# Attention and FFN gate rows: a TensorE product per batch element in place of one early product, a DRAM round trip and broadcast loads

**Profile.** How to read it: one execution, slowest core, us unless ns; L and a number is a source line. 1 busy time by engine, 2 the same in 40 slices (tenths; PEclk the granted TensorE clock), 3 DMA queues, 4 the chain that set the end, 5 groups by cost and what they waited for, 6 DMA issues and landing times.

```text
span 1138.8 us, 18621 instructions
## 1 busy us (share of the span) xinstructions
PE 1062.7 (93%) x6936; PEld 724.2 (64%) x6936; DVE 714.5 (63%) x1069; ACT 625.7 (55%) x979; POOL 377.9 (33%) x314
## 2 busy tenths in 40 slices
PE   5759999999998889999999999999999999989968
PEld 2127877787865434666666576666667666647768
DVE  1256877676577787656666756766666666664242
ACT  0126777767565666645646646555564664564431
POOL 0014457455540742213312412331422242232243
PEclk9968999999998999999999999999999999999989
DMA  9991111100311432311311221121131122100000
GB/s 338 411 268 62 38 38 38 38 19 19 112 40 54 155 88 71 94 38 48 117 52 38 85 73 55 68 77 39 48 124 44 45 90 73 48 10 2 19 10 20
DMA packets 50137, 88.36 MB, mean 78 GB/s; under 512 B 9144, under 2 KB 21432, under 8 KB 47808
## 3 DMA queue, kind: packets, MB, share of 16 engines
q1 hardware_dynamic: 45568, 82.97, 22.3%
q10 hardware_dynamic: 4480, 4.20, 1.5%
HBM read 63.79 MB, written 23.09 MB: 76 GB/s over the span
## 4 chain that ended last, share of the span: by engine, by line
PE 66%; DVE 3%; ACT 3%; issue 3%; POOL 1%; POOLq 0%; ACTq 0%; DVEq 0%
PE fill_pair L81 13%; PE bank L1303 11%; PE fill_pair L82 10%; PE fill_pair L83 10%; PE score_pair L1291 8%; PE score_pair L1272 5%; PE bank L1311 2%; ACT probs L1550 1%; PE score_pair L81 1%; PE score_pair L83 1%; PE score_pair L82 1%; DVE act_t_lo L1720 1%; PE bank L1333 1%; DVE maxes L1694 1%; PE bank L419 1%
## 5 line engine op out<-in xcount | busy, mean ns | idle before, releaser
L1694 DVE TENSOR_REDUCE maxes<-score_pair 128x2 f32<-128x1024 f32 x238 | 291.6, 1226 | 195.2 <-PE score_pair L1272 194.3
L1550 ACT ACTIVATE probs<-score_pair 128x1024 f32<-128x1024 f32 x250 | 255.4, 1023 | 201.3 <-PE score_pair L1291 201.2
L1859 POOL TENSOR_TENSOR hid_lo<-full_c,hid_hi 128x512 fp32r<-128x512 f32 x64 | 83.3, 1301 | 266.9 <-ACT hid_hi L1573 266.9
L81 PE MATMUL fill_pair<-act_t_hi,wt_hi 128*128 128x256 f32 x512 | 156.9, 306 | 1.4 <-DVE act_t_hi L1671 1.4
L82 PE MATMUL fill_pair<-act_t_lo,wt_hi 128*128 128x256 f32 x512 | 145.3, 284 | 0.0
L83 PE MATMUL fill_pair<-act_t_hi,wt_lo 128*128 128x256 f32 x512 | 145.0, 283 | 0.0
L1303 PE MATMUL bank<-probs,v 128*32 128x512 f32 x1024 | 137.3, 608 | 0.3 <-ACT probs L1550 0.2
L81 PEld LDWEIGHTS fill_pair<-act_t_hi,wt_hi 128*128 128x128 f32 x512 | 98.1, 192 | 59.8 <-issue 57.2
L1291 PE MATMUL score_pair<-stack_q,stack_k 49*128 49x512 f32 x500 | 124.4, 494 | 6.4 <-ACT probs L1550 6.2
L81 PE MATMUL score_pair<-up_hi,h_hi 128*128 128x512 f32 x256 | 105.9, 414 | 2.2 <-POOL h_lo L884 2.2
L83 PE MATMUL score_pair<-up_hi,h_lo 128*128 128x512 f32 x256 | 101.2, 395 | 0.0
(11 more groups left out here) (184 smaller groups left out, 2012.2 us busy)
## 6 DMA issues: line engine op xcount, KB each, us to landing
qk_scratch<-split SPq DMA_DIRECT2D x32, 512.0 KB, 2.8
stack_q<-qk_scratch SPq DMA_DIRECT2D x192, 64.0 KB, 2.2
stack_k<-qk_scratch SPq DMA_DIRECT2D x192, 64.0 KB, 2.2
stage<-wdd_t SPq DMA_DIRECT2D x8, 1024.0 KB, 8.9
stage<-wdu_t SPq DMA_DIRECT2D x8, 1024.0 KB, 11.8
xt<-x_t SPq DMA_DIRECT2D x8, 512.0 KB, 3.9
xres<-x SPq DMA_DIRECT2D x8, 512.0 KB, 5.1
wt_raw<-pieces SPq DMA_DIRECT2D x8, 512.0 KB, 4.4
```

Of the source, the lines that this page charges most:

```text
L81: pe.matmul(out, left[0], right[0], start=start, stop=False)
L1550: act.activation(probs[:, t % 2, 2 * jj:2 * jj + 2, :], pair[:, :, :], ACT.Exp, scale=DH ** -0.5).then_inc(exp_ready, 1)
L1694: dve.tensor_reduce(out[:, :, 4 * jj + t], pair[:, :, :], axis=AX.X, op=ALU.max).then_inc(max_ready, 1)
L1859: pool.tensor_tensor(out, value, hi, ALU.subtract)\
```

**Timings so far.**

| quantity | value |
|---|---|
| median of 3 runs | 1138.99 us (1138.63 to 1140.72) |
| the profiled execution's own time / its span | 1140.72 us / 1138.8 us |
| TensorE (PE) busy | 1062.7 us, 93% |
| VectorE (DVE) busy | 714.5 us, 63% |
| ScalarE (ACT) busy | 625.7 us, 55% |
| GpSimd (POOL) busy | 377.9 us, 33% |
| PE on the chain that ended last | 66% |

**Reference program.**

```python
# x: (8, 512, 256), t: (8, 64), alpha_w: (256, 64)
a_alpha = (t @ attn_alpha_w.T)[:, None, :]
x = x + a_alpha * _attention(_ada_rmsnorm(x, t, attn_gamma_w, attn_beta_w), W_q, W_k, W_v, W_o)
f_alpha = (t @ ffn_alpha_w.T)[:, None, :]
return x + f_alpha * _swiglu(_ada_rmsnorm(x, t, ffn_gamma_w, ffn_beta_w), gate_w, hidden_w, out_w, out_b)
```

**Change tried.** The prologue's product, its copy to SBUF, the store to DRAM and the eight broadcast loads go. The two alpha weight matrices (64 x 512 fp32) are loaded to SBUF once. In each leaving body VectorE copies one column of the conditioning (64 x 1) in step 0; in step 5, between the transposition of the maxima and the first half of the output projection, TensorE multiplies that column, broadcast over 128 columns, by the weights (an fp32 product, 64 x 128 by 64 x 512) into `M[1]`; ScalarE copies the bank to `alpha`. `alpha` has one buffer in place of two. The second half of the output projection uses `M[1]` next. GpSimd's `bias_row` now waits for ScalarE's copy in step 5.

```diff
@@
                                       kind="Internal").ap()
-        k.alpha_rows = nc.dram_tensor("alpha_rows", (NB, 2 * D), F32, kind="Internal").ap()
         transformer(k, adapter_and_mlp(k))
@@
         k.junk = sb("abs_junk", [P, 512], BF16, early)
-        k.alpha_sums = sb("alpha_sums", [NB, 2 * D], F32, early)
     with ExitStack() as mlp:
@@
     k.out_bias = sb("out_bias", [P, D], F32)
-    k.alpha = sb("alpha", [P, 2, 2, D], F32)
+    k.alpha_w = sb("alpha_w", [H, 2 * D], F32)
+    k.alpha = sb("alpha", [P, 2, D], F32)
     k.junk_t = sb("junk", [P, D], BF16)
...
     k.inverse = sb("inverse", [P, TT, 4], F32)
+    k.cond_b = sb("cond_b", [H, 1], F32)
@@
     cond_in = s("cond_in")
-    alpha_mm, alpha_evac, alpha_out = s("alpha_mm"), s("alpha_evac"), s("alpha_out")
     chunk_in = [s(f"chunk_in{i}") for i in range(SLOTS)]
@@
             sp.dma_start(stage[:, c % SLOTS, :], src).then_inc(chunk_in[c % SLOTS], DMA)
-        sp.wait_ge(alpha_evac, 1)
-        sp.dma_start(k.alpha_rows, k.alpha_sums[:, :])\
-          .then_inc(alpha_out, DMA)
         load_x(1)
@@
             pe.wait_ge(wl_ready, b * 2 + 2)
-            if b == 0:
-                pe.wait_ge(alpha_evac, 1)
             for half, f in enumerate((F1, F0)):
@@
-        def alpha_rows():
-
-            pe.matmul(F1[0:NB, :], k.cond[:, :],
-                      cw[:, W_AALPHA:W_FALPHA + 1, :].rearrange("h a d -> h (a d)"),
-                      start=True, stop=True).then_inc(alpha_mm, 1)
-
         def total():
@@
                 condition_row(2 * (c - 2) + 1)
-            if c == 6:
-                alpha_rows()
@@
                 base_weights()
-                dve.wait_ge(alpha_mm, 1)
-                dve.tensor_copy(k.alpha_sums[:, :], F1[0:NB, :])\
-                   .then_inc(alpha_evac, 1)
             if 11 <= c < 11 + 2 * DC:
@@
     k.m_full, k.m_x1, k.m_x3, k.m_y, k.m_qt = full_ready, x1_ready, x3_ready, y_ready, qt_ready
-    k.m_wl, k.m_alpha_out = wl_ready, alpha_out
+    k.m_wl = wl_ready
     k.m_prod, k.m_l0_up, k.m_wt_lo, k.m_value = prod_ready, l0_up, wt_lo_ready, value_mm
@@
     junk, rms_a, rms_c, maxes, minus_max = k.junk_t, k.rms_a, k.rms_c, k.maxes, k.minus_max
-    inverse, alpha = k.inverse, k.alpha
+    inverse, alpha_w, cond_b, alpha = k.inverse, k.alpha_w, k.cond_b, k.alpha
     out_bias, alpha_bias = k.out_bias, k.alpha_bias
@@
-    alpha_in = s("alpha_in")
+    cond_ready, alpha_mm, alpha_ready = s("cond_ready"), s("alpha_mm"), s("alpha_ready")
     ab_ready, o_mm, o_hi, o_lo = s("ab_ready"), s("o_mm"), s("o_hi"), s("o_lo")
@@
     ENTRY_T, QK, V = (2, 3), (7, 8, 9, 10), (11, 12)
-    OUT_T, WO, EXIT_T = 4, (5, 6), (11, 12)
+    OUT_T, ALPHA, WO, EXIT_T = 4, 5, (5, 6), (11, 12)
     ENTRY_FILL, OUT_FILL = (M[0], T), (T, M[0])
@@
-            def load_alpha(b):
-                if b == 0:
-                    sp.wait_ge(k.m_alpha_out, DMA)
-                wait(sp, out_scaled, (b - 1) * 2)
-                wait(sp, ab_ready, b - 1)
-                sp.dma_start(alpha[:, b % 2, :, :].rearrange("p a d -> p (a d)"),
-                             k.alpha_rows[b:b + 1, :].to_broadcast([P, 2 * D]))\
-                  .then_inc(alpha_in, DMA)
-
             def body(b, entry, attend, leave, leave_before):
...
                     load_stacks(b, 3)
-                if leave:
-                    load_alpha(b - 1)
                 if leave_before:
@@
                     load_ffn(5)
+                    sp.dma_start(alpha_w[:, :].rearrange("h (a d) -> h a d", a=2),
+                                 k.cond_w[:, W_AALPHA:W_FALPHA + 1, :]).then_inc(params_in, DMA)
                     sp.dma_start(out_bias[:, :], k.rows[:, R_OUTB, :]).then_inc(params_in, DMA)
@@
+
+            def alpha_rows(b):
+                pe.wait_ge(cond_ready, b + 1)
+                if b == 0:
+                    pe.wait_ge(params_in, 2 * DMA)
+                claim(1, alpha_ready, b + 1)
+
+                pe.matmul(M[1][:, :], cond_b[:, 0:1].to_broadcast([H, P]), alpha_w[:, :],
+                          start=True, stop=True).then_inc(alpha_mm, 1)
@@
                             out_transposes(b - 1, 1)
+                        if step == ALPHA:
+                            alpha_rows(b - 1)
                         if step in EXIT_T:
@@
+            def copy_alpha(b):
+                act.wait_ge(alpha_mm, b + 1)
+                wait(act, out_scaled, b * 2)
+                act.activation(alpha[:, :, :].rearrange("p a d -> p (a d)"), M[1][:, :],
+                               ACT.Copy)\
+                   .then_inc(alpha_ready, 1)
+
             def split_o(b, c):
@@
                             split_o(b - 1, 1)
+                        if step == ALPHA:
+                            copy_alpha(b - 1)
                         if step - 2 in WO:
@@
                 dve.wait_ge(a_full, b * 2 + 2)
-                if b == 0:
-                    dve.wait_ge(k.m_alpha_out, DMA)
                 wait(dve, v_mm, b * 2)
@@
+            def copy_cond(b):
+                wait(dve, alpha_mm, b)
+                src = k.cond[:, b:b + 1] if isinstance(b, int) else k.cond[:, bass.ds(b, 1)]
+                dve.tensor_copy(cond_b[:, :], src).then_inc(cond_ready, 1)
+
             def rest_o(b, c):
@@
                 if which == 0:
-                    dve.wait_ge(alpha_in, (b + 1) * DMA)
+                    dve.wait_ge(alpha_ready, b + 1)
                     dve.wait_ge(wo_mm, b * 2 + i + 1)
@@
                 dve.tensor_tensor(scaled, bank_i[:, :].rearrange("p (t d) -> p t d", t=2),
-                                  alpha[:, b % 2, which, :].unsqueeze(1).to_broadcast([P, 2, D]),
+                                  alpha[:, which, :].unsqueeze(1).to_broadcast([P, 2, D]),
                                   ALU.mult).then_inc((wo_scaled, out_scaled)[which], 1)
@@
                     if leave:
+                        if step == 0:
+                            copy_cond(b - 1)
                         if step == OUT_T:
@@
             def bias_row(b):
-                pool.wait_ge(params_in, DMA)
-                pool.wait_ge(alpha_in, (b + 1) * DMA)
+                pool.wait_ge(alpha_ready, b + 1)
                 wait(pool, x4b_ready, b)
-                pool.tensor_tensor(alpha_bias[:, :], alpha[:, b % 2, 1, :], out_bias[:, :], ALU.mult)\
+                pool.tensor_tensor(alpha_bias[:, :], alpha[:, 1, :], out_bias[:, :], ALU.mult)\
                     .then_inc(ab_ready, 1)
...
             def add_scaled(b, i, ready, done):
```

**Predicted.** The prediction took TensorE to set the pace in the bodies, almost without a gap. From 1138.99 us it added 4.5 us for seven bodies and took off 0.3 us for the prologue: 1143.2 us, between 1140.7 and 1145.8 us.

**After the run.** The edit cost 0.62% of the run time.

| | before | changed |
|---|---|---|
| median | 1138.90 us (4 runs) | 1146.34 us (1145.62 to 1147.24, 4 runs) |
| ratio, 95% interval | | 1.0062 (1.0045 to 1.0080) |
| profiled execution: own time / span | 1140.72 / 1138.8 us | 1144.19 / 1142.4 us |
| PE busy | 1062.7 us | 1067.7 us |

The change costs 7.4 us by the medians, slower by 0.6%. The profiled executions differ by only 3.6 us of span: the one before is the slowest of its runs, the changed one is faster than all its timed runs. Both numbers have to be accounted for.

A forecast was written before the change was run, and what follows sets the result against it.

The forecast's parts named there:

- The product's price: Step 5 of each leaving body: one fp32 product with 512 moving columns should cost TensorE 1.87 x 1.06 / 1.93 = 1.03 us.
- The wait that the product fills: Ahead of the output projection: 0.33 us wait and perhaps 0.1 us of drain filled; net 0.6 to 0.7 us per body.
- Hidden in the last body: Last body, ahead of the output projection: TensorE waited 1.67 us there, so the product is hidden.
- ScalarE, VectorE and GpSimd have room for the new work: Leaving bodies: both copies fall in idle time; GpSimd's subtraction, ended 443.68, needed 444.98, can shift some 0.6 us.
- The prologue, freed of one product: Prologue: TensorE loses 1.87 us of work, but chunks come by DMA at full share, so at most 0.3 us gained.
- The other side: Product in shadow of step 5's waits (0.40, 0.33 us), prologue's 1.87 us wholly off path: about 1137.5 us; faster 0.04.

**Why the forecast missed.**

The forecast was 1143.2 us, from 1140.7 to 1145.8 us; the first measurement is 1146.34 us, 0.5 us outside. The direction was right and so was the main cause, but the size and the range were not. A body here is one pass of `body(b)`: eight of them carry the new product, and seven of these eight also have attention.

- **Main cause of the loss.** An fp32 product of 512 columns now stands on the path of an engine that is busy 93% of the time. It lengthens six of the seven attention bodies by 0.69 us each (23.88 to 24.57 us in the traces), and the seventh by 0.68 us when the clock stays full: 4.8 us. With 8 columns in place of 512 and all else as changed the kernel took 1139.51 us beside 1139.07 us, and the bodies had their old length. The product alone, put into the kernel before, took 1143.24 us.
- **The product's price. The prediction took a product of the prologue, scaled it by the ratio of two groups of records, and got 1.03 us:** right. The chain of waits gives it 1.05 us, and a second one behind it 0.86 us. The prediction called the prologue's product the same shape; the moving side of 512 columns is the same, but the stationary side was 8 columns wide there and is 128 wide here. The Trainium skill (TensorE: Matmul & The Clock Gate, section "Wait — 56ns, not 53.3ns?") gives 215.7 ns from start to start of matmuls of 512 columns at full clock; the 0.86 us measured here is four times that.
- **The wait that the product fills. The output projection waited 0.33 us for its operand; filling that and some 0.1 us more should leave 0.6 to 0.7 us in each of seven bodies, 4.2 to 4.9 us in all:** right in six, at 0.69 us. In the seventh, the last one with attention, it is 0.68 us in the one of three traces of the changed kernel in which the clock stayed full there, and 1.35 and 2.01 us in the other two.
- **Hidden in the last body, where TensorE waited 1.67 us:** right. The wait shrank to 0.57 us, and from the last transposition of the maxima to the end the kernel kept its 94.5 us.
- **ScalarE, VectorE and GpSimd have room for the new work:** right. GpSimd's row of biases, put at 0.72 us, took 0.93 us and now stands right ahead of the subtraction that TensorE needs; that subtraction still ended 1.5 us ahead of its use. With 8 columns, where these engines kept the new work, the bodies had their old length.
- **The prologue, freed of one product, gives back 0.3 us:** not shown. With the prologue's product put back beside the new ones the kernel took 1145.05 us against 1145.15 us. The first GELU began at 89.97 us before and 90.06 us changed, and TensorE's waits for the loaded chunks grew from 12.7 to 15.9 us: the loads set the pace of that stage.
- **The other side, a time of about 1137.5 us if the product vanished in waits of 0.40 and 0.33 us and the prologue gave back 1.87 us:** it did not happen, and the number does not follow from its terms. A product that costs nothing gives 1138.99 - 1.87 = 1137.1 us; one of 1.03 us that only 0.73 us of waits hide gives 2.1 us more, 1139.2 us.
- **The step that failed: all work outside the place of the product, between the transposition of the maxima and the output projection, was taken as unchanged but for 0.3 us in the prologue, and neither the sum nor the range had a term for TensorE's clock.** The sum priced work at full clock. With 0.69 us in seven bodies and nothing from the prologue it would have given 1143.8 us, still 2.5 us below the first measurement. In single executions TensorE's clock falls to 1.2 GHz at different places, and each such place has its price: 2.76 us at the transformer's entry in the profile before, 2.64 us a little later in the second trace of the changed kernel, and 0.67 and 1.33 us in the last body with attention in two of three traces of the changed kernel. Runs of the kernel before alone spread from 1137.55 to 1141.12 us, and timed runs of the changed one from 1141.86 to 1147.24 us. Repeated twice, the changed kernel had medians of 1144.51 and 1145.15 us, both inside the forecast's range, both with a ratio of 1.0047; as the range had no room set aside for the clock, that they lie inside is partly luck. The 4.8 us of the bodies are a ratio of 1.0042, inside both intervals and just below that of the first measurement. Over the sixteen runs behind its three medians the changed kernel's mean is 1144.95 us, and over all 32 runs of the kernel before it is 1139.01 us: 5.9 us, 1.1 us more than the bodies.

Two things stay open. The first is what made the first four timed runs slower than the later ones: only the execution beside them was traced, and it was faster than all four. The second is whether the change makes the clock fall more often. In the last body with attention it fell in four of the five traces that have one new full-size product per body (two of three of the changed kernel, that of the product alone, and that with the prologue's product put back). It did not fall there in the one trace each of the kernel before, of the one with 8 columns and of the one with the product twice. That is where TensorE waits 1.0 and 1.15 us for ScalarE and then 0.6 us for VectorE, with the change and without. The numbers would fit an average of 0.5 to 1 us on top of the 4.8 us, but one trace for each kernel without the product is too few to say so, and the kernel with the product twice kept its full clock there. The Trainium skill (TensorE: Matmul & The Clock Gate, section "What's actually happening") says that the gate sets the clock by how busy TensorE has been of late, and that one kernel shows different counts of slow matmuls from run to run, by the gate's phase when the kernel starts. The traces agree in kind: in the changed kernel the same eight-record product of the last attention body took 1.86 us in one execution and 1.06 us in another.

**What to carry to other kernels.**

A small product is not small because its result is small: on TensorE it was paid by its moving columns. An fp32 row broadcast over 128 partitions with 512 columns took 1.05 us on TensorE's path, 0.86 us behind another such product, and after the old wait that it fills it cost this kernel 0.69 us per use. Where TensorE is the engine that is almost never idle, as here, a DRAM round trip with broadcast loads that nobody waits for was the cheaper way; put the product in only where a real wait is long enough, as the last body's 1.67 us was. Where medians must be forecast within 0.3%, take the spread of the kernel's own runs into the range first, and compare equal intervals between fixed instructions of two traces rather than two spans.

**What the runs showed of the hardware.**

- A product's start is cheap when it falls in a wait: with 8 columns the two records take 0.39 us by the timeline, and the body did not get longer (23.89 us, against 23.87 to 23.91 us before).
- An fp32 product of 512 columns took 1.87 us in the prologue and 1.05 us in the bodies, both under a granted clock shown as 1.00; the row by stretch of the prologue, kernel before, is below. A group of eight records took 1.93 us there, and a group of the same size took 1.93 us in the last body with attention in the third trace of the changed kernel, in a stretch where the clock had fallen. So the prologue's products look like work at 1.2 GHz, though the row shows 1.00; why it does is open. The clock's row alone does not tell the rate; the time of records of known size does.

```profile
30.00:40.00 10.00, 10.00 (x34) 2.54 (x32) 3.67 (x9) 0.00 (x0) 2.35 (x1) 1.00 1.04 398
```

- A lower mean clock over the span need not mean a longer time: the changed kernel's first traced execution had a span of 1142.4 us at 0.972 and its second one 1143.3 us at 0.982. Where the clock falls decides.
